# The first two strips of a 13x13 convolution on raw rows and columns, in another order of blocks

**Profiler page.** The page is one execution under the profiler, slowest core; times in us unless marked ns, Lnnn a source line. Parts: engine busy times, 40 slices in busy tenths (PEclk is TensorE's granted clock), DMA queues, the critical chain, the costliest instruction groups (busy, mean ns, idle before and its releaser), DMA issues.

```text
span 367.3 us, 7114 instructions; the slowest of 8 cores (357.1 to 367.3 us)
## 1 busy us (share of the span) xinstructions
PE 299.8 (82%) x2814; PEld 263.0 (72%) x2814; DVE 218.5 (59%) x413; ACT 164.9 (45%) x191; POOL 155.8 (42%) x95
## 2 busy tenths in 40 slices
PE   0010556999879899997999995999999999999991
PEld 0010546999858777885888984899979888889870
DVE  3769999879565655545629785553352552442561
ACT  1045913774592652760391870465948425022020
POOL 3028792771646506299058254046465334000000
PEclk9999988999988999998999998999999999999997
DMA  7999999899077498589879999959926754444436
GB/s 206 250 293 210 223 184 224 219 151 137 21 96 176 130 195 175 145 196 187 217 178 184 174 267 183 192 150 205 170 60 172 167 155 125 107 109 109 109 107 171
DMA packets 51104, 61.79 MB, mean 168 GB/s; under 512 B 5120, under 2 KB 49024, under 8 KB 51072
## 3 DMA queue, kind: packets, MB, share of 16 engines
q1 hardware_dynamic: 49824, 60.04, 77.0%
q10 hardware_dynamic: 1248, 1.31, 1.6%
HBM read 42.45 MB, written 18.87 MB: 167 GB/s over the span
## 4 chain that ended last, share of the span: by engine, by line
PE 54%; DVE 18%; DMA 14%; SPq 5%; issue 3%; ACT 2%; POOL 2%; DVEq 0%; ACTq 0%
PE conv L1062 38%; PE fus L1117 15%; DMA xr<-in_x 7%; DVE w_lo L789 6%; DMA out<-xr 4%; DMA z_f<-in_x 3%; DVE x_stats L735 2%; SPq L329 1%; DVE xr L878 1%; SPq L356 1%; DVE zx L488 1%; SPq L336 1%; DVE a_stats L728 1%; POOL zd L495 1%; SPq L406 1%
## 5 line engine op out<-in xcount | busy, mean ns | idle before, releaser
L1062 PE MATMUL conv<-z_hi,w_hi 128*128 128x188 f16 (+1 forms) x864 | 218.3, 253 | 25.3 <-DVE z_lo L515 17.9
L1062 PE MATMUL conv<-z_lo,w_hi 128*128 128x188 f16 (+1 forms) x864 | 218.3, 253 | 0.0
L1062 PE MATMUL conv<-z_hi,w_lo 128*128 128x188 f16 (+1 forms) x864 | 218.1, 252 | 0.0
L1062 PEld LDWEIGHTS conv<-z_hi,w_hi 128*128 128x128 f16 x864 | 86.8, 100 | 33.9 <-DVE z_lo L515 17.9
L629 ACT ACTIVATE xr<-y 32x384 f32<-32x384 f32 x92 | 50.5, 549 | 116.0 <-DVE y L856 115.0
L1062 PEld LDWEIGHTS conv<-z_lo,w_hi 128*128 128x128 f16 x864 | 86.4, 100 | 13.6 <-issue 13.2
L1062 PEld LDWEIGHTS conv<-z_hi,w_lo 128*128 128x128 f16 x864 | 86.4, 100 | 0.4
L1117 PE MATMUL fus<-xr,wx 128*128 128x384 f32 x188 | 74.9, 513 | 9.7 <-DVE xr L878 9.7
L878 DVE SCALAR_TENSOR_TENSOR xr<-fus,bias,rest 128x384 f32<-128x384 f32 x94 | 56.4, 613 | 37.7 <-PE fus L1117 35.9
L515 POOL TENSOR_TENSOR z_lo<-zd,z_hi 128x735 f16<-128x735 f32 x23 | 36.5, 1606 | 72.5 <-ACT z_hi L611 72.5
L590 ACT ACTIVATE z_f<-z_f,shf,scl 64x2112 f32<-64x2112 f32 (+2 forms) x29 | 49.9, 1735 | 6.7 <-DMA z_f<-in_x 4.9
(11 more groups left out here) (103 smaller groups left out, 171.6 us busy)
## 6 DMA issues: line engine op xcount, KB each, us to landing
xr<-in_x SPq DMA_DIRECT2D x60, 288.0 KB, 8.5
out<-xr SPq DMA_DIRECT2D x48, 288.0 KB, 3.6
z_f<-in_x SPq DMA_DIRECT2D x64, 132.0 KB, 10.3
rest<-in_x SPq DMA_DIRECT2D x48, 96.0 KB, 2.8
out<-xr SPq DMA_DIRECT2D x48, 96.0 KB, 3.5
xr<-in_x SPq DMA_DIRECT2D x6, 384.0 KB, 10.1
att_in<-in_x SPq DMA_DIRECT2D x6, 384.0 KB, 5.5
z_f<-in_x SPq DMA_DIRECT2D x14, 120.0 KB, 6.6
```

Source lines behind the costliest of these rows:

```text
L1062: ins = nc.tensor.matmul(dst[:, :, n0:n1], w, z[:, par, j, e, p:p + NR, n0 + m:n1 + m], start=(first and i == 0 and n == 0), stop=(last an ...
```

**Timings so far.**

- time, median of 2 runs: 368.03 us (367.88 to 368.17)
- profiled execution: its own time / its span: 369.13 / 367.3 us
- spans of the 8 cores in it: 357.1 to 367.3 us
- TensorE matmul busy: 299.8 us (82%), 2814 instructions
- VectorE / ScalarE / GpSimd busy: 218.5 / 164.9 / 155.8 us
- moved by DMA: 61.79 MB, mean 168 GB/s
- chain that ended last: PE 54%, DVE 18%, DMA 14%, SP's queue 5%

**Reference program.**

```python
def _gn(v, G=32, eps=1e-5): ...        # group norm over 32 groups of 2 channels
def _forward(x, w1, b1, w2, b2, lk_filter, fusion_w, fusion_b):   # x: (16, 64, 192, 192)
    F_att, F_idt = (x[:, :16], x[:, 16:])
    pooled = F_att.mean(axis=(2, 3))
    h1 = jax.nn.gelu(pooled @ w1.T + b1, approximate=False)
    k = (h1 @ w2.T + b2).reshape(B, 16, 3, 3)
    ...                                # out_dk: depthwise 3x3 of F_att with k, per image
    out_lk = lax.conv_general_dilated(F_att, lk_filter, (1, 1), padding=((6, 6), (6, 6)), ...)  # 16 -> 16, 13x13
    out = jnp.concatenate([out_lk + out_dk, F_idt], axis=1)
    return jnp.einsum('bchw,oc->bohw', out, fusion_w) + fusion_b[None, :, None, None]
return x + _forward(_gn(x), ...)
```

**Patch.** Strips 0 and 1 are computed without row differences: for each of XS, XE and XO one accumulation of 16 blocks over 8 row groups at once, in a bank of its own (3 products instead of 9). The blocks of strip 0 go by the order in which weights come: outer, sides, then the middle ones with the 3x3 kernel. The middle weights of image 0 are made on VectorE instead of GpSimd, and all 12 tile statistics of image 0 stand ahead of the loop over strips 2 to 11. Raw rows are loaded once, and ScalarE's normalisation writes both column phases from one copy; the rows of strips 2 and 3 are asked for earlier. In the loop evictions of the fusion stand ahead of statistics. Of the diff, the core (the small rewrites in the root and deviation helpers are left out):

```diff
...
-PRE_STATS, EARLY_STATS = 1, 4
-STATS = {(0, 8): 3, (1, 3): 2, (1, 5): 2, (1, 7): 1, (4, 3): 1, (4, 7): 1, (5, 3): 2, (5, 7): 2, (6, 3): 3, (6, 7): 3}
+BEFORE = 3, 7, 11
+A_CHUNKS = {(2, 4): (0,), (2, 5): (1,), (2, 6): (2,), (2, 7): (3,), (2, 8): (4, 5)}
+STATS = {(4, 3): 1, (4, 7): 1, (5, 3): 2, (5, 7): 2, (6, 3): 3, (6, 7): 3}
...
-        def load_raw(eng, s, columns=range(PW)):
+        def load_raw(eng, s, halves=range(2)):
...
-                eng.wait_ge(z_diff, s)
-            for ix in columns:
-                for h, (i0, n) in enumerate(rows_of(t)):
-                    p0 = NQ * t - 1 + i0 - (1 - h)
-                    col = 2 - 2 * ix
-                    for l in range(2):
-                        at = 64 * ix + 32 * h + 16 * l
-                        eng.dma_start(z_f[at:at + 16, s % 2, i0:i0 + n, col:col + W],
-                                       raw_v[image, 1 - h, l, 0:ATT, p0:p0 + n, :]).then_inc(raw_loaded[s % 2], 16)
+            if s == 1:
+                eng.wait_ge(z_norm, 2)
+            elif s > 1:
+                eng.wait_ge(z_cols, s - 1)
+            for h in halves:
+                i0, n = rows_of(t)[h]
+                p0 = NQ * t - 1 + i0 - (1 - h)
+                for l in range(2):
+                    at = 32 * h + 16 * l
+                    eng.dma_start(z_f[at:at + 16, 0 if s and s % 2 == 0 else 1, i0:i0 + n, 2:2 + W],
+                                  raw_v[image, 1 - h, l, 0:ATT, p0:p0 + n, :]).then_inc(raw_loaded[s % 2], 16)
+        def direct(z, s):
+            return z[:, s, :, :, :, :].rearrange("p j e r n -> p (j e r n)")[:, 0:3 * ZI * MW].rearrange("p (e i n) -> p e i n", e=3, i=ZI)
+        def direct_bank(s, e):
+            return fus[:, 0, 0:2 * NP] if (s, e) == (1, XO) else conv[:, 3 * s + (XS, XE, XO).index(e), 0:2 * NP]
         def bank_of(g):
...
                 if n == R - 6:
+                    load_raw(sp, 2)
...
                 if n == R - 3:
-                    load_raw(sp, 2)
+                    load_raw(sp, 3)
...
-        def differences(engine, eng, s, rows=(JA, JB)):
+        def differences(engine, eng, s):
...
             engine.tensor_tensor(zx[:, XO, :, :], z_f[:, s % 2, :, 2:ZC:4], odd, ALU.subtract).then_inc(z_cols, 1)
-            row_differences(engine, eng, s, rows)
-        def row_differences(engine, eng, s, rows):
             eng.wait_ge(z_cols, s + 1)
-            for j in rows:
+            for j in (JA, JB):
...
             last.then_inc(z_diff, 1)
+        def tap_product(engine, e):
+            at = wf[:, 2 * e, 1:3, :].rearrange("p b (n o) -> p (b n) o", o=ATT)
+            n = NTAP // 2
+            return engine.tensor_tensor(
+                at, vtap[:, n * e:n * e + n].rearrange("p (n o) -> p n o", o=1).to_broadcast([128, n, ATT]),
+                c("delta").rearrange("p (o m) -> p o m", o=1).to_broadcast([128, n, ATT]), ALU.mult)
...
-            row_differences(nc.gpsimd, pool, 0, (JB,))
             pool.wait_ge(edge_sums, 2)
+            pool.wait_ge(mids_ready, 1)
             nc.gpsimd.tensor_tensor(eab, ef[:, :, 0:4:2, :], ef[:, :, 1:4:2, :], ALU.add).then_inc(edge_sums, 1)
-
-            split_low(nc.gpsimd, pool, 0, (JB, JAB), z_rest)
-            mids_of(0)
-            for s in range(1, S):
-                if s > 1:
-                    differences(nc.gpsimd, pool, s)
+            link(nc.gpsimd.tensor_tensor(wab[:, :, :, :], wf[:, :, 0:4:2, :], wf[:, :, 1:4:2, :], ALU.add), mids_ready)
+            for s in range(2, S):
+                differences(nc.gpsimd, pool, s)
                 split_low(nc.gpsimd, pool, s)
...
             def normalise(s, ix):
                 image, t = divmod(s, T)
-                act.wait_ge(raw_loaded[s % 2], 128 * (s // 2 + 1))
+                act.wait_ge(raw_loaded[s % 2], 64 * (s // 2 + 1))
...
                 for i, a, b, r0, r1 in normalise_jobs(t):
-                    if i == ix and (s or b - a == 64):
-                        at = z_f[a:b, s % 2, r0:r1, 2 - 2 * ix:2 - 2 * ix + W]
-                        last = nc.scalar.activation(at, at, ACT.Identity, bias=shf[a:b, image:image + 1], scale=scl[a:b, image:image + 1])
+                    if i == ix:
+                        dst = z_f[a:b, s % 2, r0:r1, 2 - 2 * ix:2 - 2 * ix + W]
+                        src = z_f[a - 64 * ix:b - 64 * ix, s % 2 if s else 1, r0:r1, 2:2 + W]
+                        scale, shift = (v[a - 64 * ix:b - 64 * ix, image:image + 1] for v in (scl, shf))
+                        last = nc.scalar.activation(dst, src, ACT.Identity, bias=shift, scale=scale)
                 last.then_inc(z_norm, 1)
             def odd_columns(s):
...
                     act.wait_ge(z_ready, s)
-                    act.wait_ge(z_rest, 1)
+                    act.wait_ge(z_rest, 2 * min(s, 2))
...
                 nc.scalar.activation(zx[:, XS, :, :], z_f[:, s % 2, :, 1:ZC:4], ACT.Copy).then_inc(z_mid, 1)
+            def direct_high(s, e):
+                nc.scalar.activation(direct(z_hi, s)[:, e, :, :], zx[:, e, :, :], ACT.Copy).then_inc(z_top, 1)
+            def share_direct(s):
+                act.wait_ge(conv_done, NK * s + 3)
+                act.wait_ge(conv_scale, 1)
+                if s:
+                    act.wait_ge(post, 8)
+                nc.scalar.activation(ab[:, :, :].rearrange("p e n -> p (e n)"), direct_bank(s, XS), ACT.Copy,
+                                     scale=cscale[:, 0:1]).then_inc(shared_out, 1)
...
             odd_columns(0)
+            act.wait_ge(z_mid, 1)
+            direct_high(0, XS)
...
             scaled(w_hi[:, JA, :, 0, 0, :], wf[:, :, 0, :], static_high)
+            scaled(w_hi[:, JB, :, 0, 1, :], wf[:, :, 3, :], static_high)
+            act.wait_ge(z_cols, 1)
+            direct_high(0, XE)
+            direct_high(0, XO)
+            hidden_of(0)
...
             scaled(w_hi[:, JA, :, 1, :, :], ef[:, :, 0:4:2, :], static_high)
-            split_high(0)
-            hidden_of(0)
             scaled(w_hi[:, JB, :, 1, :, :], ef[:, :, 1:4:2, :], static_high)
-            scaled(w_hi[:, JB, :, 0, 1, :], wf[:, :, 3, :], static_high)
+            for ix in (1, 0):
+                normalise(1, ix)
+            odd_columns(1)
+            act.wait_ge(z_mid, 2)
+            mids_high_of(0, JA)
+            mids_high_of(0, JB)
+            direct_high(1, XS)
+            for ix in (1, 0):
+                normalise(2, ix)
+            act.wait_ge(z_cols, 2)
+            direct_high(1, XE)
+            direct_high(1, XO)
...
             scaled(w_hi[:, JAB, :, 1, :, :], eab, static_high)
-            for ix in range(PW):
-                normalise(1, ix)
-            odd_columns(1)
-            for j in mids_order(0):
-                mids_high_of(0, j)
-            split_high(1)
-            for ix in range(PW):
-                normalise(2, ix)
+            share_direct(0)
+            mids_high_of(0, JAB)
             odd_columns(2)
-            for s in range(S):
+            place(0, 0)
+            place(0, 1)
+            split_high(2)
+            for ix in (1, 0):
+                normalise(3, ix)
+            share_direct(1)
+            odd_columns(3)
+            place(1, 0)
+            for s in range(2, S):
...
                     if k == 0:
-                        if 0 < s < S - 1:
+                        if s < S - 1:
                             split_high(s + 1)
-                        if s >= 1:
-                            place(s - 1, 1)
+                        place(s - 1, 1)
...
             def normalise_rest():
-                dve.wait_ge(raw_loaded[0], 128)
+                dve.wait_ge(raw_loaded[0], 64)
                 for ix, a, b, r0, r1 in normalise_jobs(0):
-                    if ix or b - a < 64:
-                        at = z_f[a:b, 0, r0:r1, 2 - 2 * ix:2 - 2 * ix + W]
-                        last = nc.vector.tensor_scalar(at, at, scl[a:b, 0:1], shf[a:b, 0:1], ALU.mult, ALU.add)
+                    if ix:
+                        last = nc.vector.tensor_scalar(z_f[a:b, 0, r0:r1, 0:W], z_f[a - 64:b - 64, 1, r0:r1, 2:2 + W],
+                                                       scl[a - 64:b - 64, 0:1], shf[a - 64:b - 64, 0:1], ALU.mult, ALU.add)
                 last.then_inc(z_norm, 1)
+            def direct_columns(s, e):
+                dve.wait_ge(z_mid, s + 1)
+                nc.vector.tensor_tensor(zx[:, e, :, :], z_f[:, s, :, (0 if e == XE else 2):ZC:4], zx[:, XS, :, :],
+                                        ALU.subtract).then_inc(z_left if e == XE else z_cols, 1)
+            def direct_low(s, e, done):
+                dve.wait_ge(z_top, 3 * s + 1 + (XS, XE, XO).index(e))
+                nc.vector.tensor_tensor(direct(z_lo, s)[:, e, :, :], zx[:, e, :, :], direct(z_hi, s)[:, e, :, :], ALU.subtract).then_inc(done, 1)
+            def join_direct(s):
+                dve.wait_ge(shared_out, s + 1)
+                for e in range(2):
+                    dve.wait_ge(conv_done, NK * s + 6 + 3 * e)
```

(204 more changed lines are left out.)

7 lines of the change are left out of this document (2 added, 5 removed).

**Estimate beforehand.** The prediction took the kernel around the change as bound less by TensorE than by what VectorE hands it. Gains of 3.5 us in strips 0 and 1 and 5.5 us in strip 2 gave 359.5 us, range 354 to 366.

**After the run.** Run time went down by 5.7%.

The kernel takes 345.34 us (median of 11 runs, 344.64 to 347.95) against 367.39 us (10 runs): a ratio of 0.9428, 95% interval 0.9392 to 0.9465, or 21 us of 367 (22 by the medians). The forecast was 359.5 us with 354 to 366. Ratios, and what is said of core spans over several executions, leave out executions in the chip's slower state, and medians do not: these are three of twelve with evictions first, one of four with raw rows once and one of twenty of the kernel before.

The account below looks back on a forecast made before the run.

Parts of the forecast that it names:

- its sum: Whole kernel: 3.5 us gained in strips 0 and 1 plus 5.5 us in strip 2, 9 of 368 us.
- behind it TensorE is nearly full, so the sum reaches the end: Behind strip 2: TensorE has almost no idle time, so the 9 us gained earlier reach the end of the kernel.
- The first two strips: Strips 0 and 1: TensorE starts at 35.5 us and ends strip 1 near 85.5 instead of about 89, 3.5 us.
- Strip 2: Strip 2: strip 3's raw rows are loaded and normalised ahead, shared product leaves near 95 instead of 103.72 us, 5.5 us.
- The way to the other side: Strip 2: z_lo, waiting on ScalarE, comes after 90 us, so 11 us of added matmuls are not hidden: 369 us.

Follow-up runs that it names:

- evictions first: In the kernel before, only the fusion's evictions moved ahead of the tile statistics in the loop over products: 368.78 us against 366.87, ratio 1.0033.
- raw rows once: In the kernel before, only the raw rows of strips 2 to 11 loaded once, both column phases written from that copy: 360.50 us against 368.55, ratio 0.9781.

**Why the forecast missed: its sum ended at strip 2.**

The change gave 21 us where 8.5 were forecast, and the time lies below the range. The outcome has two causes. The larger: three edits to loads and order (raw rows of strips 2 to 11 loaded once, those of strip 3 asked for early, the fusion's evictions ahead of statistics), put into the old kernel without the direct form, brought it from 368.55 to 355.27 us (ratio 0.9658, 0.9625 to 0.9691). The remaining 8 to 10 us down to 345.34 lie ahead of strip 3, and 7.1 of them are there when TensorE starts its first strip (medians over the cores: at 41.2 us with the three edits, at 34.1 in the new kernel). There the direct form and its order of blocks act; the other edits that act there too (middle weights made on VectorE, statistics ahead of the loop, the rows of strip 2 asked for earlier and those of strips 0 and 1 loaded once) were not tried apart from it.

**The step that failed** was "behind it TensorE is nearly full, so the sum reaches the end". It took the stretch behind strip 2 as fixed, but strips 4 to 8 were 6.6 us shorter on the median core and 10.6 on the slowest, which is the core that the profile shows. On that core the 23.7 us gained by the start of the last strip are 5.7 to the end of strip 1, 7.5 in strip 2 and 10.6 in strips 4 to 8; without the last the time would have come near 354 us (367.4 less 13.1, an estimate), the lower end of the range. The old profile had shown the room: between 200 and 300 us TensorE was busy for 95.7 of 100 us, between 150 and 175 us for 22.5 of 25 with a clock of 0.93, and its waits listed 9.7 us of the fusion for VectorE's evictions (the last step on a fusion, which adds bias and residual rows and frees a bank). "Nearly full" is an average; the missing part was mainly one kind of wait (2.05 us in strip 4 and 4.26 us in strip 6 on the core shown) and the low clock behind it, which two edits named in the diff (evictions first, raw rows once), but priced nowhere in the sum, take away together. In the kernel after, that wait is 1.8 us and the clock full from 40 us until near the end.

**Why those waits were there.** Not only because evictions stood behind statistics: turned round alone in the old kernel, the order gave nothing (368.78 against 366.87 us), and the eviction then waited 5.1 us for its own residual rows. The loads were late. Loading raw rows twice, about 5 MB more on the same queue, cost the new kernel 6 to 8 us (353.65 against 345.34; 6.2 by the ratios), and loading them once gave the old one 8.0 us (360.50 against 368.55). With raw rows once, strip 4 and strips 6 to 8 still take 27.6 and 66.0 us on the median core (before: 29.0 and 67.4); with evictions first and the rows of strip 3 early as well, 26.0 and 64.0, to the tenth those of the new kernel. A part of what the loads cost is spread between cores: in the profiled executions the slowest core's last strip began 6.7 us after the median core's in the old kernel, 2.3 us with raw rows once, 1.2 us in the new kernel, and 5.4 us when the second load was put back there. The prediction read the profile of one core and had no term for that. Whether bytes or the number of issues on the queue make the loads late was not separated; the second load doubles both for the raw rows.

**The first two strips: mechanism right, size off.** TensorE's start was forecast at 35.5 and came at 35.82 us on the core shown (before: 40.99), and after it there is not one wait until strip 1 is done. The forecast had 2 us of waits and 2 us of low clock; the trace has no wait, and half pace only up to 38.4 us, where steps of 384 columns shorten from 0.32 to 0.17 us. The last matmul of strip 1 ends at 90.32 us before and 84.66 after, 5.7 us earlier on the core shown and 7.6 on the median core, where 3.5 were forecast. The forecast's 89 us for the old kernel was short because it took 0.08 us for 192 columns from 62 matmuls in 5 us, a count that takes in those lying partly in the window; the steps are 0.084 us. Before, the granted clock was 0.86 from 40 to 65 us with TensorE busy for 16.5 of 25 us (a mean over stretches at its two levels, 1.2 and 2.4 GHz); after, it was 1.00 with all 25 busy. The Trainium skill says under "The HAM clock gate" (TensorE: Matmul & The Clock Gate) that the clock is throttled by default and activity releases it. The trace agrees: the low stretches follow the pauses. The direct form, with nearly a third more TensorE work in those strips (288 steps of 0.166 us against 432 of 0.084 at the full clock, 48 against 36 us), cost about what the pauses and the low clock had cost: from TensorE's start to the end of strip 1 the core shown took 49.3 us before and 48.8 after. So the gain in these strips is the earlier start.

**Strip 2: right in kind.** The forecast hung 5.5 us on the raw rows of strip 3, which held ScalarE and with it the shared product (ScalarE's first step on a strip's products). From the end of strip 1 to the shared product of strip 3 the gain was 7.5 us on the core shown (from 37.6 to 30.1 us) and 4.9 on the median core. Asked for early in the old kernel, those rows gave 3.2 us (363.67 against 366.87; 4.5 by the ratio), and 2.7 us at the start of strip 3 on the median core. The shared product of strip 2 left at 93.02 us (forecast: near 95). The rest goes with the statistics' mean, ready at 89.17 instead of 95.75 us, and with the clock, which stood at 0.50 from 108 to 113 us before and stays at 1.00 after; how it divides was not tried.

**The way to the other side did not come.** The forecast's way to no gain was that the low parts of strip 2's input (z_lo) come after 90 us, so that the 11 us of added matmuls are not hidden. They were complete at 80.8 us, ahead of TensorE, which reached strip 2 at 84.5 us, and the added matmuls stood in time that had been idle or slow.

**What to carry to other kernels.**

Price every edit that a diff names, also those that look like tidying: here raw rows loaded once were worth 8 us alone, as much as all that the change does ahead of strip 3 beyond loads and order (8 to 10 us). Behind the place of a change, look in the list of waits for those of the engine that sets the time, rather than at its busy share: 9.7 us in five waits were as large as the forecast's whole sum of 9 us. When the time is that of the slowest of eight cores, compare the cores before summing: what makes them differ (late loads for the most part, in this kernel) can be gained on top of what the median core gains, 23.7 against 18.2 us at the start of the last strip in the executions profiled here.

**What the hardware showed that was not expected.**

In the new kernel the two small w_lo pieces of the middle blocks took 3.27 and 4.20 us on VectorE, from 47.04 and 50.24 us; a piece of twice their size took 1.82 us beside an idle GpSimd, at 59.24 us. GpSimd ran two additions then, which ended at 49.49 and 53.62 us, and the two pieces ended at 50.31 and 54.44 us, each 0.82 us behind one of them: as if they waited for the whole addition and then ran at their own pace (half of 1.82 us is 0.91). The Trainium skill says under "SBUF: two separate sides" (SBUF — State Buffer) that a VectorE operation with two SBUF inputs and a GpSimd operation that reads SBUF exclude each other for a whole instruction. These rows agree. So a loss of some 5.6 us (7.47 less 1.82, an estimate) stayed in place though the middle weights had moved from GpSimd to VectorE; it fell into time in which TensorE had blocks to do.

Loads also move how far equal cores drift apart. Over the executions recorded the spans of the eight cores spread by 4.8 to 12.5 us in the old kernel and by 3.1 to 3.6 with raw rows loaded once; by 1.6 to 5.7 in the new kernel and by 7.8 to 9.9 with the second load put back. Loads are not all of it: with raw rows still loaded once, but the evictions behind the statistics, it was 2.8 to 5.7 us.
